# A convolution block on eight cores: tile 1's z in two halves around t1 of tile 0, and the output bias by two routes

## The diff under test

- TensorE's list: t1 of tile 0 comes between the two channel halves of tile 1's z; z of tile 2 is made whole ahead of t1 of tile 1 (its second half stood behind the making of P).
- ScalarE's and VectorE's lists follow: t1 of tile 0 is taken between the halves of tile 1's z, and the first tap of tile 0 (both channel halves) comes between the halves of res2 of tile 1.
- po's bias: po_b is split in two parts and written in two spare columns behind tile 0's pixels in res_h and res_l; tile 0's post product runs over 322 columns instead of 320, and ScalarE adds column 320 of each output bank to b_out before it takes tile 0's output.
- ffn2's bias alone is made by matmuls, 8 of 64 columns instead of 16 of one column for both biases. They write bank t1_ps[0] instead of out_ps[0], so t1 of tile 2 waits for VectorE's take_b_out, which stands where it stood in VectorE's list; post of tile 0 waits for it no more.

```diff
@@ -49,6 +49,7 @@
 PASSES = [(0, 0), (1, 0), (0, 1)]
 FIRST_LATE = 7
 Z_FIRST = 2
+BIAS_COLUMNS = 2
 RES_PARTS = [KC] * 2 + [1] * (TILES - 2)
 ADD_BY_DMA = TILES - 2
 EPS = 1e-5
@@ -163,7 +164,9 @@
         z_ps, t1_ps, f1_ps = banks("z_ps"), banks("t1_ps"), banks("f1_ps")
         out_ps2 = ctx.enter_context(nc.psum_tensor("out_ps", [128, 2, BANK], f32))
         out_ps = [out_ps2[:, c, :] for c in range(2)]
-        b_out_ps = out_ps[0][:, 0:2 * KC]
+        b_out_ps = t1_ps[0][:, 0:BIAS_WIDE * KC]
+        po_bias_ps = [ps[:, npx(0):npx(0) + 1] for ps in out_ps]
+        bias_columns = slice(npx(0), npx(0) + BIAS_COLUMNS)
 
         def b1_part(q):
             return t1_ps[1][:, q * BIAS_WIDE * KE:(q + 1) * BIAS_WIDE * KE]
@@ -185,7 +188,8 @@
         zeros_set = sem("zeros_set")
         w1_made, p_made, w2_made = sem("w1_made"), sem("p_made"), sem("w2_made")
         b1_made, b1_taken = sem("b1_made"), sem("b1_taken")
-        b_out_made, b_out_taken = sem("b_out_made"), sem("b_out_taken")
+        b_out_made, b_out_taken, b_out_whole = sem("b_out_made"), sem("b_out_taken"), sem("b_out_whole")
+        po_b_high, po_b_low = sem("po_b_high"), sem("po_b_low")
         w1_copied, p_copied, w2_copied = sem("w1_copied"), sem("p_copied"), sem("w2_copied")
         pi_split, post_split = sem("pi_split"), sem("post_split")
         w1_split, w2_split = sem("w1_split"), sem("w2_split")
@@ -364,6 +368,8 @@
                     pe.wait_ge(pi_split, 2)
                 if t == 1:
                     pe.wait_ge(b1_taken, 2)
+                if t == 2:
+                    pe.wait_ge(b_out_taken, 1)
                 for c in range(KC):
                     if t > 1:
                         wait_for(pe, t1_taken, t - 1, 2 * KC, 2 * c + 2)
@@ -400,24 +406,26 @@
                 if t == 0:
                     pe.wait_ge(post_split, 2)
                     pe.wait_ge(w2_split, 2)
-                    pe.wait_ge(b_out_taken, 1)
+                    pe.wait_ge(po_b_high, 1)
+                    pe.wait_ge(po_b_low, 1)
+                columns = npx(t) + (BIAS_COLUMNS if t == 0 else 0)
                 for c in range(KC):
                     if t - 1 < ADD_BY_DMA:
                         wait_for(pe, out_taken, t - 1, KC, 1 + c)
                     else:
                         pe.wait_ge(out_added, KC * (t - 1 - ADD_BY_DMA) + 1 + c)
-                    mov = [[m[:, t % RES_SLOTS, k, 0:npx(t)] for m in (res_h, res_l)] for k in range(KC)]
-                    products(out_ps[c][:, 0:npx(t)], [chunk(post_hl, k, c) for k in range(KC)], mov, True, False)
+                    mov = [[m[:, t % RES_SLOTS, k, 0:columns] for m in (res_h, res_l)] for k in range(KC)]
+                    products(out_ps[c][:, 0:columns], [chunk(post_hl, k, c) for k in range(KC)], mov, True, False)
 
 
             def make_b_out():
+
                 pe.wait_ge(p_copied, 1)
-                pe.wait_ge(w2_split, 1)
+                wait_for(pe, t1_taken, 1, 2 * KC, 2)
                 for o in range(KC):
-                    for i, (w, b) in enumerate(((r_p, "ffn2_b"), (r_post, "po_b"))):
-                        for q in range(KC):
-                            last = mm(b_out_ps[:, 2 * o:2 * o + 1], w[:, q, o * 128:(o + 1) * 128], v(b, q),
-                                      start=(i == 0 and q == 0), stop=(i == 1 and q == KC - 1))
+                    for q in range(KC):
+                        last = mm(b_out_ps[:, BIAS_WIDE * o:BIAS_WIDE * (o + 1)], r_p[:, q, o * 128:(o + 1) * 128],
+                                  v("ffn2_b", q).to_broadcast([128, BIAS_WIDE]), start=(q == 0), stop=(q == KC - 1))
                 last.then_inc(b_out_made, 1)
 
 
@@ -485,13 +493,13 @@
             z_stage(0)
             keep_warm(FILL)
             make_b1(1)
-            z_stage(1)
+            z_stage(1, 0, 1)
             t1_stage(0)
-            z_stage(2, 0, 1)
+            z_stage(1, 1, 2)
+            z_stage(2)
             t1_stage(1)
             make_p(0)
             make_p(1)
-            z_stage(2, 1, 2)
             make_w2(0)
             make_w2(1)
             z_stage(3, 0, 1)
@@ -536,10 +544,10 @@
     
 
 
-            def affine_z(t):
+            def affine_z(t, first=0, stop=KC):
                 if t == 0:
                     act.wait_ge(bn_step, BN_STEPS)
-                for k in range(KC):
+                for k in range(first, stop):
                     wait_for(act, z_done, t, KC, 1 + k)
                     activation(xres_sb[:, t, k, 0:npx(t)].rearrange("p (n e) -> p n e", e=2),
                                z_ps[k][:, 0:npx(t)].rearrange("p (e n) -> p n e", e=2), ACT.Identity,
@@ -566,7 +574,7 @@
                                x_sb[:, t % X_SLOTS, k:k + step, 0:npx(t)], ACT.Copy).then_inc(res_h_done, 1)
 
 
-            def take_t1(t):
+            def take_t1(t, first=0, stop=KC):
                 if not exists(t):
                     return
                 if t == 0:
@@ -619,8 +627,19 @@
                 wait_slot(act, out_stored, t - 2)
                 for k in range(KC):
                     wait_for(act, out_ready, t, KC, 1 + k)
+                    if t == 0:
+                        activation(b_out[:, k:k + 1], po_bias_ps[k], ACT.Identity, bias=b_out[:, k:k + 1]) \
+                            .then_inc(b_out_whole, 1)
+                        act.wait_ge(b_out_whole, k + 1)
                     activation(xres_sb[:, t % 2, k, 0:npx(t)], out_ps[k][:, 0:npx(t)], ACT.Identity,
                                bias=b_out[:, k:k + 1]).then_inc(out_taken, 1)
+
+            def po_bias_high():
+                act.wait_ge(vecs_loaded, 16)
+                for k in range(KC):
+                    last = activation(res_h[:, 0, k, bias_columns], v("po_b", k).to_broadcast([128, BIAS_COLUMNS]),
+                                      ACT.Copy)
+                last.then_inc(po_b_high, 1)
 
             def copy_w1(k):
                 act.wait_ge(w1_made, k + 1)
@@ -651,14 +670,16 @@
             load_vec()
             load_toep()
             bn_root()
+            po_bias_high()
             copy_w1(0)
             copy_w1(1)
             copy_pi()
             affine_z(0)
             res_high(0)
-            affine_z(1)
+            affine_z(1, 0, 1)
+            take_t1(0)
+            affine_z(1, 1, 2)
             res_high(1)
-            take_t1(0)
             take_t1(1)
             copy_p()
             affine(2)
@@ -762,10 +783,10 @@
                    ALU.add).then_inc(taken, 1)
 
 
-            def res2(t):
-                if not exists(t):
-                    return
-                for k in range(KC):
+            def res2(t, first=0, stop=KC):
+                if not exists(t):
+                    return
+                for k in range(first, stop):
                     wait_for(dve, affine_done, t, KC, 1 + k)
                     if t < Z_FIRST:
                         wait_slot(dve, x_loaded, t)
@@ -835,6 +856,7 @@
                 if not ADD_BY_DMA <= t < TILES:
                     return
                 dve.wait_ge(xres_loaded[t % 2], 16)
+                dve.wait_ge(b_out_whole, KC)
                 for k in range(KC):
                     wait_for(dve, out_ready, t, KC, 1 + k)
                     y = xres_sb[:, t % 2, k, 0:npx(t)]
@@ -847,19 +869,29 @@
                 add_bias(b1, b1_part(1), BIAS_WIDE, b1[:, :], b1_made, KC, b1_taken)
 
             def take_b_out():
-                add_bias(b_out, b_out_ps, 2, vv("post_b"), b_out_made, 1, b_out_taken)
+                add_bias(b_out, b_out_ps, BIAS_WIDE, vv("post_b"), b_out_made, 1, b_out_taken)
+
+            def po_bias_low():
+                dve.wait_ge(po_b_high, 1)
+                for k in range(KC):
+                    last = tt(res_l[:, 0, k, bias_columns], v("po_b", k).to_broadcast([128, BIAS_COLUMNS]),
+                              res_h[:, 0, k, bias_columns].bitcast(f32), ALU.subtract)
+                last.then_inc(po_b_low, 1)
 
             dve.wait_ge(vecs_loaded, 16)
             bn_program()
+            po_bias_low()
             split_w1(0)
             split_w1(1)
             split_pi()
             res2(0)
             res_low(0)
             take_b1()
-            res2(1)
+            res2(1, 0, 1)
+            taps(0, 0, 1)
+            res2(1, 1, 2)
             res_low(1)
-            taps(0, 0, 8)
+            taps(0, 1, 8)
             res2(2)
             split_g1(0)
             split_w2(0)
```

## What the kernel has to compute

```python
inv = rsqrt(bn_var + 1e-5)
h = (x - bn_mean) * (bn_gamma * inv) + bn_beta
res2 = irfft2(rfft2(h) * (alpha_real + 1j * alpha_imag))
t = conv1x1(res2, pi_w, pi_b)
y = gelu(dwconv3(t, dw_w, dw_b))
y = conv1x1(y, fpw_w, fpw_b)
y = gelu(conv1x1(y, ffn1_w, ffn1_b))      # 512 channels
y = conv1x1(y, ffn2_w, ffn2_b)            # back to 256
h = conv1x1(y, po_w, po_b) + res2
out = conv1x1(h, post_w, post_b) + x
```

## The kernel as it stood

| what | value |
|---|---|
| time, median of 3 | 259.96 us (259.41 to 293.23) |
| profiled execution: its own time, and the span of its slowest core | 261.7 us, 259.9 us |
| spans of the eight cores | 256.8 to 259.9 us |
| TensorE busy (matmul / weight load) | 252.8 us (97%) / 222.3 us (86%) |
| VectorE busy | 221.7 us (85%) |
| ScalarE busy | 176.8 us (68%) |
| chain that ended last, by engine | PE 88%, DMA 4%, DVE 3%, ACT 2%, issue 1%, SPq 1% |
| waits: TensorE idle before z of tile 1, until its DMA | 1.7 us |

### One profiled run, no edit

The page is one execution under the profiler, slowest core; times in us unless marked ns, Lnnn a source line. Parts: engine busy times, 40 slices in busy tenths (PEclk is TensorE's granted clock), DMA queues, the critical chain, the costliest instruction groups (busy, mean ns, idle before and its releaser), DMA issues.

```text
span 259.9 us, 3630 instructions; the slowest of 8 cores (256.8 to 259.9 us)
## 1 busy us (share of the span) xinstructions
PE 252.8 (97%) x1306; PEld 222.3 (86%) x1306; DVE 221.7 (85%) x340; ACT 176.8 (68%) x261; POOL 16.1 (6%) x21
## 2 busy tenths in 40 slices
PE   7979899999999999999999999999999999999995
PEld 4779799998888888988889888888888888888895
DVE  2548999999999999999799799797996999978332
ACT  4549798879648787597595775976857575656450
POOL 1000000002100100101001001010010010101000
PEclk9979999999999999999999999999999999999999
DMA  6999554021656370570733705107033052354421
GB/s 153 277 322 306 173 158 137 22 83 11 165 113 194 47 233 32 77 233 5 168 138 52 200 0 79 76 0 151 3 43 108 0 78 77 57 142 82 134 93 50
DMA packets 14520, 29.07 MB, mean 112 GB/s; under 512 B 1167, under 2 KB 12295, under 8 KB 14375
## 3 DMA queue, kind: packets, MB, share of 16 engines
q1 hardware_dynamic: 10960, 22.97, 27.4%
q0 software_dynamic: 3264, 5.74, 14.8%
q10 hardware_dynamic: 279, 0.14, 0.2%
HBM read 22.29 MB, written 6.55 MB: 111 GB/s over the span
## 4 chain that ended last, share of the span: by engine, by line
PE 88%; DMA 4%; DVE 3%; ACT 2%; issue 1%; SPq 1%
PE out_ps L331 40%; PE f_ps L331 27%; PE t_ps L331 12%; PE z_ps L354 9%; DMA xw_sb<-in_xw 4%; DVE acc_sb L816 2%; PE out_ps L419 1%; ACT acc_sb L582 0%; ACT acc_sb L592 0%; ACT t_sb L580 0%; SPq L280 0%; DVE g_l L823 0%; SPq L279 0%; ACT xres_sb L544 0%; ACT g_h L595 0%
## 5 line engine op out<-in xcount | busy, mean ns | idle before, releaser
L816 DVE SCALAR_TENSOR_TENSOR acc_sb<-t_sb,vecs,acc_sb 128x480 f32<-128x480 f32 (+1 forms) x224 | 139.9, 693 | 0.7 <-ACT acc_sb L582 0.7
L608 ACT ACTIVATE g_sb<-f_ps,b 128x480 f32<-128x480 f32 (+1 forms) x56 | 35.8, 640 | 36.8 <-PE f_ps L331 36.7
L830 DVE TENSOR_TENSOR g_l<-g_sb,g_h 128x960 fp32r<-128x960 f32 (+1 forms) x28 | 31.1, 1111 | 17.1 <-ACT g_h L612 17.0
L331 PE MATMUL f_ps<-g_h,w_h 128*128 128x480 f32 (+1 forms) x112 | 42.3, 377 | 0.4 <-DVE g_l L823 0.4
L331 PE MATMUL f_ps<-g_h,w_l 128*128 128x480 f32 (+1 forms) x112 | 41.4, 369 | 0.0
L331 PE MATMUL out_ps<-g_l,w_h 128*128 128x480 f32 (+1 forms) x112 | 41.4, 369 | 0.0
L331 PE MATMUL out_ps<-g_h,w_l 128*128 128x480 f32 (+1 forms) x112 | 41.3, 369 | 0.0
L331 PE MATMUL f_ps<-g_l,w_h 128*128 128x480 f32 (+1 forms) x112 | 41.3, 369 | 0.0
L331 PE MATMUL out_ps<-g_h,w_h 128*128 128x480 f32 (+1 forms) x112 | 41.2, 368 | 0.0
L354 PEld LDWEIGHTS z_ps<-toep_sb,xw_sb 120*128 120x128 f32 (+1 forms) x224 | 28.8, 201 | 3.9 <-DMA xw_sb<-in_xw 1.8
L354 PE MATMUL z_ps<-toep_sb,xw_sb 120*128 120x120 f32 (+1 forms) x224 | 29.3, 285 | 2.2 <-DMA xw_sb<-in_xw 1.7
(11 more groups left out here) (80 smaller groups left out, 349.4 us busy)
## 6 DMA issues: line engine op xcount, KB each, us to landing
xw_sb<-in_xw SPq DMA_DIRECT2D x12, 512.0 KB, 4.7
x_sb<-in_x SPq DMA_DIRECT2D x12, 480.0 KB, 6.0
out<-xres_sb SPq DMA_DIRECT2D x12, 480.0 KB, 2.8
xres_sb<-in_x POOLq DMA_DIRECT2D x11, 480.0 KB, 5.7
t_sb<-in_raw_w SPq DMA_DIRECT2D x1, 1024.0 KB, 14.2
xw_sb<-in_xw SPq DMA_DIRECT2D x2, 320.0 KB, 5.4
x_sb<-in_x SPq DMA_DIRECT2D x2, 320.0 KB, 6.5
g_sb<-in_raw_w SPq DMA_DIRECT2D x2, 256.0 KB, 4.1
```

The costliest lines, as they stand in the source:

```text
L331: ins = mm(dst, stat[i][a], mov[i][b], start=(first and i == 0 and p == 0), stop=(last and i == n - 1 and p == len(PASSES) - 1))
L608: activation(g2_sb[:, c, 0:npx(t)], f1_ps[c % 2][:, 0:npx(t)], ACT.Gelu, bias=b1[:, c:c + 1]).then_inc(gelu2_done, 1)
L816: stt(a, t1_rows(tiles, k, dh, dw), tap_w(dh, dw, k), a, ALU.mult, ALU.add) \
L830: tt(g2_l[:, two, 0:npx(t)], g2_sb[:, two, 0:npx(t)], g2_h[:, two, 0:npx(t)].bitcast(f32), ALU.subtract).then_inc(g2_l_done, 1)
```

## Measured

New time over old: 1.0148, so slower.

The changed kernel takes 263.3 us (median of 8 runs, 262.98 to 264.36); the kernel before, timed beside it, 259.62 us. The ratio is 1.0148, with a 95% interval of 1.0129 to 1.0166: slower by 3.7 us, clear of the uncertainty and under 2%. Single executions near 292 us (one of 25 of the kernel before, with granted clocks of 0.81 to 0.86 on the cores of one die) are left out of every ratio and of every median of spans.

The account below looks back on a forecast made before the run. TensorE was taken to bound the kernel from 31 us on. 260.0 + 1.7 us for the gap gave 261.7 us, or 263.4 with a clock fall (55%); it said 262.7 us, range 260.6 to 264.3.

Parts of the forecast that it names:

- The length of the gap: TensorE ahead of t1 of tile 2: idle some 2.2 us until VectorE takes the bias; t1 starts 1.7 us later.
- The rival: At VectorE's take of the bias: reached 1.5 us sooner through early taps, wait under 0.84 us, time 259.6 us; no separate chance.
- Nothing gives a loss back: TensorE behind t1 of tile 2: the 1.7 us lost there stays lost, since TensorE bounds all of the rest.
- The clock: TensorE behind the new wait: granted clock may fall to 0.50, costing about 1.7 us more; chance 55%.
- The saved matmuls: TensorE's bias matmuls ahead of t1 of tile 2: half of them go, 1.68 / 2 = 0.84 us saved.
- strongest way to a time not slower: At t1 of tile 2: VectorE reaches the bias 1.5 us sooner, wait under the 0.84 us saved, 259.6 us; no separate chance.
- The order of tiles 0 to 2: At the start: remaining 14 taps end within 0.3 us of before; w1 of tile 0 up to 0.5 us later.
- The spare columns: Tile 0's post: 2 columns beside 320 cost next to nothing; ScalarE's two extra operations, near post of tile 1, perhaps 0.2 us.
- sum with the clock: Whole kernel: 261.7 us with the wait's 1.7 us loss, plus about 1.7 us for a fallen clock, giving 263.4 us.

## Review

### Why the prediction was right in its outcome, and where a step of it failed

**The main cause is the wait for the bias bank.** The change put ffn2's bias into the bank that t1 of tile 2 (the product pi on res2) needs next, and left VectorE's reading of it behind res2 of tile 3 in VectorE's list. TensorE stood still for 2.3 us on every core, and on most of them its granted clock fell with it. With the bias in its old bank and the rest of the change kept, the kernel took 1.0045 of the time before instead of 1.0148; with the bias part alone and the old order it took 1.0155. So the wait and what follows from it are worth about 2.7 us of the 3.7. With VectorE's reading moved ahead of res2 of tile 3, which cut the wait to 1.0 us, it took 1.0042.

**The length of the gap.** The prediction had 2.2 us of gap and t1 of tile 2 1.7 us later than before. Measured: 2.3 us, and 1.58 us later counted from w1 of tile 0 (7.85 against 6.27 us). This came from two facts of the profile before: VectorE was busy without a gap up to that take, so its arrival was fixed, and TensorE's chain ran straight through the bias matmuls into t1. The rival, that VectorE reaches the bias 1.5 us sooner, did not come: it was there 7.65 us after w1 of tile 0 on core 3, against 7.71 us in the kernel before (cores 4 and 7).

**Nothing gives a loss back.** The prediction said that nothing behind the gap makes up for it. Right: z of tile 5 starts 1.57 us later on cores with full clock, and w2 of tile 2 1.6 us later. TensorE is the chain for all the rest.

**The clock.** The prediction gave a fall of the clock behind the gap a chance of 55%, at 1.7 us. In the profiled execution the granted clock fell to 0.50 (1.2 GHz) on five of eight cores, between 0.6 us before the end of the gap of 2.3 us and 1.2 us behind it, and those were 1.26 to 1.56 us later at z of tile 5 than the three where it stayed at 2.4 GHz. The twelve matmuls behind the gap took 4.44 us on such a core and 2.88 us on another. Since the time is the slowest core's, one core is enough, and so 55% was too low: each of nine executions of the changed kernel had three to seven such cores. Counted over all executions, 45 of 72 core records have a mean clock under 0.996, against 1 of 192 for the kernel before and 2 of 80 with the bias in its old bank. With the gap filled with unused matmuls, no core of the profiled execution fell, and the cores ended at 259.6 to 260.2 us instead of 260.6 to 261.6 us. The Trainium skill says in "TensorE: Matmul & The Clock Gate", in Part 1, that the clock is one of two levels, half or full, and that the state depends on recent activity and on where the engine's work happens to lie, so that it varies between runs. The trace agrees: with the same gap and the same program it was five cores of eight in this execution and between three and seven in the others.

**The saved matmuls: the step that failed.** The prediction counted 0.84 us saved (half of 1.68). Its sum does not use them, since the gap's end is set by VectorE; but its strongest way to a time not slower counted them as time that shortens the path, on the ground that TensorE bounds all of the rest. The 8 matmuls do end sooner: with the bias in its old bank, t1 of tile 2 began 0.88 us sooner than before. But it bought next to nothing, because TensorE then waited for VectorE: t1 of tile 3 for the low part of res2, by which half of the gain was gone, and z of tile 5 for res2 of tile 4, which VectorE reached when it always had (z of tile 5 began 18.66 us after w1 of tile 0, against 18.73). In the kernel before TensorE came to that handoff less than 0.2 us behind VectorE, and VectorE had no idle time up to about 48 us. A view that gives TensorE 88% of the chain does not tell how far behind the second engine is. The time forecast for the kernel with the bias in its old bank, 258.8 to 259.6 us, failed for the same reason (261.04 measured, 260.15 before).

**The order of tiles 0 to 2.** The prediction had it neutral at the taps and up to 0.5 us later at w1 of tile 0. By itself the new order measured a ratio of 1.0017 (0.9992 to 1.0041), with w1 of tile 0 0.6 us later in the median of the cores of one execution, but with core spans only 0.2 us longer over all (258.0 against 257.8 us). The last step ahead of w1 of tile 0 changed hands: before, w1 waited 0.4 us for VectorE (the low part of gelu's output); now TensorE itself comes later, since t1 of tile 1 waits 0.3 us for res2's parts and the making of W2 0.7 us for ScalarE's copy of P. The earlier first tap shortened nothing.

**The spare columns.** The prediction had next to nothing for them on TensorE, and perhaps 0.2 us through ScalarE, at post of tile 1. In every kernel that has them post of tile 1 took 2.73 us and the stretch from w2 of tile 2 to w2 of tile 3 17.76 to 17.77 us (medians of the cores), in both that lack them 2.63 and 17.56 us. So 0.1 us came where it was expected and 0.2 us one tile later; with the bias in its old bank w2 of tile 3 stood 0.3 us behind the kernel before. ScalarE's two additions took 0.25 us each, and with the waits around them its output of tile 0 grew from 0.8 to 1.4 us. That it is these which delay the second half of w2 of tile 2 is an inference; no run took them away alone.

**The number.** From w1 of tile 0 to w2 of tile 3 a core with full clock lost 1.85 us (67.88 against 66.03): 1.6 us for the gap, the rest for the spare columns. Whole spans agree. Over nine executions of the changed kernel the cores with full clock have a median span of 259.7 us and those with a fallen clock 261.2 us, and the kernel before has 257.8 us over 24 executions: 1.9 us for gap and columns and 1.5 us for the clock. The slowest core's median is 261.6 against 258.4 us, 3.3 us; the timed medians differ by 3.7 us, and the 0.4 us between the two is not assigned, as the 24 executions were not timed beside the nine. The prediction's sum with the clock was 263.4 us, and its 262.7 us was a mean of two outcomes of which only the slower one occurred. That 263.3 us lies so close to 263.4 is partly luck: the kernel before took 259.6 and not 260.0 us, the clock and the gap cost 1.5 and 1.6 us and not 1.7 us each, and the spare columns, which that sum left out, added some 0.3 us.

### What to carry to other kernels

When a result moves to another bank, ask who writes that bank next and where in its own list the reader comes to it: here the next writer came at once and the reader 2.3 us later. Before counting matmuls removed from the longest chain as gained, look at the second engine's timeline over the same stretch; if it has no idle time up to the next handoff, they may not be gained. A gap in TensorE of about 2 us is to be charged with a second cost through the clock, here 1.5 us on most of the cores.

The Trainium skill, "PSUM — Partial Sum Buffer", in "PSUM bank collisions raise a hardware error", has the rule to guard the buffer by bank (in full, by bank and group of 32 partitions) and not by address. By that rule even a bias in columns that the next writer leaves alone would hold the bank until it is read; here t1's 480 columns cover the bias anyway, and no run shows a collision.

### What was not expected of the hardware

A gap of 1.0 us left the clock at 1.00 on all eight cores, one of 2.3 us dropped it on five and, in the kernel with the bias part of the change alone, on six. In the profile before, a gap of 1.7 us on core 7, in wait for a load of z's input, dropped it to 0.50 as well, while gaps of 0.5 and 0.7 us for the same load on two other cores did not. And the eight matmuls of 64 columns took as long for each as the sixteen of one column (0.81 us for the eight with the bank put back and 1.70 us for the sixteen, each from their first to the start of t1 behind them), so width was free and the count was what cost.
